# Eight-head graph attention: three buffers for turned exponentials, x parked in DRAM, attention and scaling one tile step later

**Profile.** One profiled execution on the slowest core, in us unless ns is written; L12 is line 12 of the kernel. 1 busy time (PEld: TensorE's weight loads), 2 busy tenths in 40 slices (PEclk: granted clock), 3 DMA queues, 4 the chain that ended last, 5 costly groups with the idle time before them and its releaser, 6 DMA issues. The chain is left out here.

```text
span 3138.6 us, 55707 instructions
## 1 busy us (share of the span) xinstructions
PE 2562.4 (82%) x14130; PEld 1266.1 (40%) x14130; DVE 2494.1 (79%) x4175; ACT 2306.8 (73%) x3003; POOL 2029.7 (65%) x1120
## 2 busy tenths in 40 slices
PE   6856666666848999999999999999996887695785
PEld 4411111111434555555555555555553554353231
DVE  5689999999677888888888888888885898434895
ACT  1578888888548888888888888888885776221664
POOL 2379999999637777777777777777774001101786
PEclk9989999999959999999999999999998999796898
DMA  6187787878329999999999999999996000001000
GB/s 197 43 197 210 210 209 207 209 207 211 91 37 181 182 183 184 183 183 183 184 183 183 184 183 182 182 184 183 183 184 113 1 0 1 29 1 45 7 4 27
DMA packets 1147508, 435.36 MB, mean 139 GB/s; under 512 B 1106608, under 2 KB 1109808, under 8 KB 1146288
## 3 DMA queue, kind: packets, MB, share of 16 engines
q1 hardware_dynamic: 1147440, 434.52, 65.4%
HBM read 155.43 MB, written 6.29 MB: 52 GB/s over the span
## 5 line engine op out<-in xcount | busy, mean ns | idle before, releaser
L1364 POOL TENSOR_TENSOR Ln<-Z,Hn 128x1024 f16<-128x1024 f32 x512 | 1093.3, 2135 | 352.9 <-ACT Hn L1524 351.4
L1573 DVE CUSTOM_DVE_ANT_0 Z<-psS,neg 128x1024 f32<-128x1024 f32 x512 | 625.3, 1221 | 179.8 <-PE psS L1409 153.9
L1514 ACT ACTIVATE Z<-Z,nb,TS 128x1024 f32<-128x1024 f32 x512 | 630.5, 1232 | 129.6 <-DVE nb L1583 128.2
L845 POOL TENSOR_TENSOR X<-elu,cc 128x1024 f32<-128x1024 f32 x256 | 601.8, 2373 | 50.0 <-DVE elu L905 25.7
L1524 ACT ACTIVATE Hn<-Z 128x1024 f16<-128x1024 f32 x512 | 541.2, 1057 | 55.9 <-ACT Z L1514 42.3
L1409 PE MATMUL psS<-XT,GT 128*128 (+1 forms) x2048 | 530.5, 382 | 3.8 <-DVE mx L1573 1.6
L1425 PE MATMUL psAtt<-EH,XP 128*128 128x512 f16 x1024 | 391.6, 382 | 62.1 <-DMA EL<-Ln 60.7
L1426 PE MATMUL psAtt<-EL,XP 128*128 128x512 f16 x1024 | 391.0, 382 | 0.0
L926 ACT ACTIVATE elu<-v,aggP 128x1024 f32<-128x1024 f32 x256 | 294.0, 1149 | 77.6 <-DVE v L897 73.1
L860 PE MATMUL psB<-BS,SEL 128*128 (+1 forms) x512 | 162.4, 400 | 219.0 <-DVE v L897 212.2
L897 DVE SCALAR_TENSOR_TENSOR v<-hT,aggP,psB 128x1024 f32<-128x1024 f32 x256 | 325.5, 1271 | 12.5 <-PE psB L860 11.9
(11 more groups left out here) (341 smaller groups left out, 4444.9 us busy)
## 6 DMA issues: line engine op xcount, KB each, us to landing
cc<-coef_rows SPq DMA_DIRECT2D x512, 256.0 KB, 4.1
EH<-Hn SPq DMA_TRANSPOSE x512, 3.3
EL<-Ln SPq DMA_TRANSPOSE x512, 3.3
adjT<-in_adjT SPq DMA_DIRECT2D x4, 1024.0 KB, 12.1
adjn<-in_adj SPq DMA_DIRECT2D x8, 512.0 KB, 5.9
X<-in_x SPq DMA_DIRECT2D x2, 2048.0 KB, 9.8
gP<-in_xT SPq DMA_DIRECT2D x8, 256.0 KB, 5.3
adjT<-adjH SPq DMA_DIRECT2D x1, 2048.0 KB
```

The lines of the kernel that those rows point to most:

```text
L845: pool.tensor_tensor(out=y[:, k, :], in0=el[:, k, :], in1=cc[:, k, :], op=ALU.mult)\
L1364: pool.tensor_tensor(out=Ln[:, r, :], in0=Z[:, r, :], in1=Hn[:, r, :], op=ALU.subtract)\
L1514: act.activation(Z[:, r, :], Z[:, r, :], ACT.Exp, bias=nb[:, r:r + 1], scale=TS[q][:, 0:1], accum_out=rs[q][:, t:t + 1]).then_inc(S["exps" ...
L1573: dve.tensor_tensor_reduce(out=Z[:, r, :], in0=psS[t % 2][:, :], in1=neg[:, t, :], scale=1.0, scalar=LOWEST, op0=ALU.add, op1=ALU.max, acc ...
```

**Old kernel.**

- median of three runs: 3141.8 us (3138.12 to 3143.94)
- the profiled execution: 3140.36 us, its span 3138.6 us
- 1400 to 2200 us: mask passes: 280, so 22.86 us for eight
- 1550 to 1750 us: TensorE, VectorE, ScalarE, GpSimd busy: 190.74, 168.72, 175.45, 152.83 us of 200
- the same: DMA share: 0.96, 183 GB/s
- DMA transposes at the stage's end: issued at 2384.63, 2386.01, 2387.39, 2388.77 us
- mean of one: mask 1221 ns (+83 to read its maximum), bias 214: VectorE
- copy of sums Rs 681, scaling OT 686, g_low 688: VectorE
- exponential 1232 ns (+187 to read its sum), high part 1057, relu 670: ScalarE
- low part 2136 ns: GpSimd
- x in from DRAM, 2048 KB, issue to landing: 9.8 us
- preparation of the layer: begins at 888.49 us, last work at 919.11 us

**Reference program.**

```python
def gat_layer(x, graph, W, b):
    h = x @ W
    s = jnp.einsum('bnd,bmd->bnm', h, h) * graph
    s = jnp.where(s == 0.0, NEG_INF, s)
    a = jax.nn.softmax(s, axis=2)
    return jnp.einsum('bnm,bmd->bnd', a, h) + b
heads = jax.vmap(lambda W, b: gat_layer(flow_x, graph, W, b))(Wh, bh)
x = jax.nn.leaky_relu(cat, negative_slope=0.01)      # cat: the 8 heads side by side
out = gat_layer(x, graph, W_out, b_out)
return jax.nn.leaky_relu(out, negative_slope=0.01)
```

**Modification.** EH and EL get a third buffer, taken in turn by half after half, so the loop's body holds six units instead of two, and the DMA queue waits for the attention three halves back. The space comes from Z, which now lies in the buffer of x; x is written to DRAM during the preparation and read back in the first block of the output layer. The attention of half 0 goes from steps 6 and 7 to step 7 and step 0 of the next unit, that of half 1 from steps 2 and 3 to steps 3 and 4. The scaling goes from steps 0 and 4 to steps 1 and 5. The product with W stays in steps 2 and 6, the relu in 2 and 6, and the product with W_out in 4 and 0.

```diff
@@ l1_prepare @@
+            @block.sync
+            def _(sp):
+                sp.dma_start(st["x_parked"].rearrange("p (t b f) -> p t b f", b=B, f=D), X[:, :, :, :]).then_inc(parked, 16)
+                sp.wait_ge(parked, 16)
@@ l1_heads @@
-        Z = m.sb("Z1", [P, RING, N])
+        Z = st["Z"]
-        EH = [m.sb(f"EH{k}", [P, NT, HALF], F16) for k in range(2)]
-        EL = [m.sb(f"EL{k}", [P, NT, HALF], F16) for k in range(2)]
+        EH = [m.sb(f"EH{k}", [P, NT, HALF], F16) for k in range(3)]
+        EL = [m.sb(f"EL{k}", [P, NT, HALF], F16) for k in range(3)]
...
-            with eng.Fori(1, U // 2 - 1) as i:
-                unit(2 * i, 0)
-                unit(2 * i + 1, 1)
-            unit(U - 2, 0)
-            unit(U - 1, 1, last=True)
+            with eng.Fori(0, (U - 4) // 6) as i:
+                for k in range(6):
+                    unit(6 * i + 2 + k, (k + 2) % 6)
+            unit(U - 2, (U - 2) % 6)
+            unit(U - 1, (U - 1) % 6, last=True)
+
+        def turned_into(k, half):
+            return (2 * k + half) % 3
@@ l1_heads, sync: turn @@
-                    if r == 0 and not (first and half == 0):
-                        if not first:
-                            sp.wait_ge(S["o_ps"], 2 * u + half - 1)
-                            apart(sp, c)
+                    to = turned_into(k, half)
+                    if r == 0 and not first and not (second and half == 0):
+                        sp.wait_ge(S["o_ps"], 2 * u + half - 2)
+                        apart(sp, c)
...
@@ l1_heads, tensor: behind and unit @@
-                    if t == 0 and not second:
-                        times_wout(2 * u - 3, q)
+                    if t == 0:
+                        if not second:
+                            times_wout(2 * u - 3, q)
+                        attend(u - 1, (k - 1) % 6, 0, 4)
                     if t == 1:
                         spread_sums(2 * u - 1)
                     if t == 2:
                         times_w(u - 1, 1 - q, 0, second)
+                    if t == 3:
                         turned(u - 1, 1)
-                        attend(u - 1, 1, 0)
-                    if t == 3:
-                        attend(u - 1, 1, 4)
+                        attend(u - 1, (k - 1) % 6, 1, 0)
                     if t == 4:
                         times_wout(2 * u - 2, 1 - q)
+                        attend(u - 1, (k - 1) % 6, 1, 4)
                     if t == 6:
                         times_w(u - 1, 1 - q, 1)
...
-                        if t == 6:
+                        if t == 7:
                             turned(u, 0, first)
-                            attend(u, 0, 0)
-                        if t == 7:
-                            attend(u, 0, 4)
+                            attend(u, k, 0, 0)
@@ l1_heads, vector: behind @@
-                    if t == 0:
+                    if t == 0 and not second:
+                        add_h2(2 * u - 3, u - 2, 1)
+                    if t == 1:
                         scale(2 * u - 2, second)
-                        if not second:
-                            add_h2(2 * u - 3, u - 2, 1)
-                    if t == 1:
                         copy_sums(2 * u - 1)
                     if t == 4:
+                        add_h2(2 * u - 2, u - 1, 0)
+                    if t == 5:
                         scale(2 * u - 1)
-                        add_h2(2 * u - 2, u - 1, 0)
@@ l1_output, first block @@
+            @block.sync
+            def _(sp):
+                sp.dma_start(X[:, :, :, :], x_parked.rearrange("p (t b f) -> p t b f", b=B, f=D)).then_inc(x_back, 16)
+                sp.wait_ge(x_back, 16)
@@ layer1 @@
+            st = dict(c, H2=H2, x_parked=x_parked, Z=X[:, :, :, :].rearrange("p (k t) b f -> p k (t b f)", k=4),
...
```

More of the change, by code:

```diff
@@ L1179, in l1_prepare @@
         psX = [m.ps(f"psX{i}", [P, N], F16) for i in range(2)]
+        parked = m.sem("l1p_parked")
         S = {k: m.sem("l1p_" + k) for k in ("x_hi", "x_lo", "m_ps", "m_abs", "m_max", "pow2", "inv", "scale", "ms",
@@ L1336, in _, with turn, unit @@
             def _(sp):
-                def turn(u, t, first=False):
+                def turn(u, k, t, first=False, second=False):
                     g, half, r = NT * u + t, t // 4, t % 4
-                    if r == 0 and not (first and half == 0):
-                        if not first:
-                            sp.wait_ge(S["o_ps"], 2 * u + half - 1)
-                            apart(sp, c)
+                    to = turned_into(k, half)
+                    if r == 0 and not first and not (second and half == 0):
+                        sp.wait_ge(S["o_ps"], 2 * u + half - 2)
+                        apart(sp, c)
                     sp.wait_ge(S["hi"], g + 1)
                     apart(sp, c)
-                    sp.dma_start_transpose(EH[half][:, :, cols(r)], Hn[:, r, :]).then_inc(hi_turned[r], 16)
+                    sp.dma_start_transpose(EH[to][:, :, cols(r)], Hn[:, r, :]).then_inc(hi_turned[r], 16)
                     sp.wait_ge(S["lo"], g + 1)
                     apart(sp, c)
-                    sp.dma_start_transpose(EL[half][:, :, cols(r)], Ln[:, r, :]).then_inc(lo_turned[r], 16)
-                def unit(u, q, first=False, second=False, last=False):
+                    sp.dma_start_transpose(EL[to][:, :, cols(r)], Ln[:, r, :]).then_inc(lo_turned[r], 16)
+                def unit(u, k, first=False, second=False, last=False):
+                    q = k % 2
                     for t in range(NT):
-                        turn(u, t, first)
+                        turn(u, k, t, first, second)
                 phases(sp, unit)
@@ L1419, in turned, with attend @@
                         pe.wait_ge(lo_turned[r], 16 * (2 * u + half + 1))
-                def attend(u, half, j0):
+                def attend(u, k, half, j0):
                     b, _ = bh(u)
+                    e = turned_into(k, half)
                     for j in range(j0, j0 + 4):
-                        pe.matmul(psA[:, :], XP[:, j, b, :], EH[half][:, j, :], start=(j == 0), stop=False)
-                        last = pe.matmul(psA[:, :], XP[:, j, b, :], EL[half][:, j, :], start=False, stop=(j == NT - 1))
+                        pe.matmul(psA[:, :], XP[:, j, b, :], EH[e][:, j, :], start=(j == 0), stop=False)
+                        last = pe.matmul(psA[:, :], XP[:, j, b, :], EL[e][:, j, :], start=False, stop=(j == NT - 1))
                     if j0:
@@ L1456, in times_wout, with behind @@
                     last.then_inc(S["h2_ps"], 1)
-                def behind(u, q, t, first=False, second=False):
+                def behind(u, k, t, first=False, second=False):
+                    q = k % 2
                     if first:
                         return
-                    if t == 0 and not second:
-                        times_wout(2 * u - 3, q)
+                    if t == 0:
+                        if not second:
+                            times_wout(2 * u - 3, q)
+                        attend(u - 1, (k - 1) % 6, 0, 4)
                     if t == 1:
@@ L1484, in unit @@
                             scores(*new)
-                        behind(u, q, t, first, second)
+                        behind(u, k, t, first, second)
                         if not last:
@@ L1505, in _ @@
                 for t in range(NT):
-                    behind(U, 0, t)
+                    behind(U, U % 6, t)
                 times_wout(2 * U - 1, 1)
@@ L1669, in _, with l1_output @@
                 add_h2(2 * U - 1, U - 1, 1)
-def l1_output(nc, c, X, H2, bout):
+def l1_output(nc, c, X, H2, bout, x_parked):
     with ExitStack() as ctx:
@@ L1683, in l1_output @@
         with nc.Block() as block:
-            absd, part_max, all_max, step = (m.sem(k) for k in ("absd", "part_max", "all_max", "scale_step"))
+            absd, part_max, all_max, step, x_back = (m.sem(k) for k in ("absd", "part_max", "all_max", "scale_step", "x_back"))
+            @block.sync
+            def _(sp):
+                sp.dma_start(X[:, :, :, :], x_parked.rearrange("p (t b f) -> p t b f", b=B, f=D)).then_inc(x_back, 16)
+                sp.wait_ge(x_back, 16)
             @block.scalar
@@ L2019, in layer1 @@
         H2 = m.sb("H2", [P, NT, B, D])
+        x_parked = nc.dram_tensor("x_parked", [P, NT * B * D], F32).ap()
         with ExitStack() as inner:
             mi = Mem(nc, inner)
-            st = dict(c, H2=H2, XT1=mi.sb("XT1", [P, B, N], F16), XT2=mi.sb("XT2", [P, B, N], F16),
+            st = dict(c, H2=H2, x_parked=x_parked, Z=X[:, :, :, :].rearrange("p (k t) b f -> p k (t b f)", k=4), XT1=mi.sb("XT1", [P, B, N], F16), XT2=mi.sb("XT2", [P, B, N], F16),
                       XP=mi.sb("XP", [P, NT, B, 2 * D], F16), M12=mi.sb("M12", [P, HEADS, D], F16),
@@ L2026, in layer1 @@
             l1_heads(nc, c, st)
-        l1_output(nc, c, X, H2, w["l1"]["bout"])
+        l1_output(nc, c, X, H2, w["l1"]["bout"], x_parked)
```

**Effect.** Slower: a run takes 6.4% more time than it did.

The changed kernel takes 3342.59 us (median of 4 runs, 3340.33 to 3344.38) against 3141.91 us before. The ratio is 1.064, with a 95% interval of 1.0621 to 1.0658: 201 us slower. The profiled execution has a span of 3341.6 us.

The account below looks back on a forecast made before the run. No engine was taken as full; late scaling and relu would stretch the unit from 22.86 to 25.4 us, 2.5 us in each of some 62 units, 157 us, with x's load at most 9.8: forecast 3300 us, range 3170 to 3350.

Parts of the forecast that it names:

- The scaling would come 1.1 us too late for TensorE, twice a unit: Heads' stage, steps 1 and 5: OT ready 3.4 us after the scores begin, TensorE has 2.3 us of work, waits 1.1.
- The relu would come late as well, and the unit would take 25.4 us: Heads' stage: yr ready at 9.4 us; halves of 12.9 and 12.5 us make 25.4 a unit against 22.86.
- The 157 us: Whole heads' stage: 2.5 us lost in each of some 62 units.
- The forecast of 3300 us: Whole kernel: forecast time, range 3170 to 3350 us; chance of slower by over 0.2% was 0.78.
- The load of x would cost at most 9.8 us: Parking of x in DRAM: the store hides behind the preparation, the load back costs at most its 9.8 us.
- The other side: Scaling and relu still in time: unit falls to 22.1 us, kernel to 3092 us; chance of over 0.2% faster 0.17.
- The 1.38 us a transpose: Heads' stage: once the wait goes, transposes at 1.38 us each, read at the stage's end, set 22.1 us a unit.
- 0.85 us of waiting of TensorE a unit: Heads' stage before the change: of TensorE's 1.2 us wait, 0.85 ahead of attention matmuls, mostly for the last turned tile.
- the statement that no engine was full: Heads' stage before the change, 22.86 us a unit: no engine is full, TensorE waits about 1.2 us a unit.
- The third buffer takes the wait away: Heads' stage: third buffer and later attention remove TensorE's wait ahead of attention, 0.85 us a unit.

**Why the prediction was right in its direction and 43 us short.**

**What decided it: 142 us of chain, 68 us of loop body.** With attention and scaling one step later alone the kernel took 3283.42 us against 3141 us; with the body of six units alone 3209.27 us. The sum, 210 us, accounts for the 201 measured to within 9 us. With both the scaling moved ahead of the mask and the relu ahead of the exponential, the later attention alone took 3138.75 us, so its price was these two places in the order of VectorE and ScalarE: nothing of it was left. Nor was it the two buffers: with the new order alone the DMA queue stood for 2.2 to 2.4 us once a unit, as it would if it waited for the attention to free one, but with the attention as late and the two places mended it never stood for more than 0.8 us.

- *The scaling would come 1.1 us too late for TensorE, twice a unit.* Right. The changed kernel waited 67.7 us for the scaled output OT in 30.5 units, 1.1 us each time. The scaling stood behind the mask and bias of the same step, and its readers had not moved.
- *The relu would come late as well, and the unit would take 25.4 us.* Right. With the new order alone a unit took 25.3 us, and TensorE waited 0.6 us for each relu. The 157 us for it were 142.
- *The long body.* This term was missing from the sum, though the diff shows it: with the body of six units alone the kernel was 68 us slower, and six units took 7.6 us more. In the whole execution the two instruction queues moved 129 and 131 packets, where the body of two units left them at 34 each. That kernel runs at the pace of its DMA queue, and the loss is there: in 800 us 60 of 532 transposes took 1.45 to 2.81 us to issue, where before none took over 1.33, 43.8 us more in all (5.5 turns of 7.6 us are 42), 55 of the 60 within 1 us of a packet of instructions on one queue. In the changed kernel the DMA queue is not the pace; it stands for 4.0 to 5.6 us after each turn. There TensorE stood 2.2 to 2.3 us at a turn and then had a granted clock of about 0.5 for 7 to 11 us, and the body with the buffers cost 59 us more than the new order alone; how much of it is the standing, the clock or the transposes, no run separates. The Trainium skill, page "Runtime: NRT & Kernel Launch", section "Instruction fetch mechanics", says that a taken branch to a target outside the page window forces a DMA fetch of the target page before the engine goes on; the gap of 2.33 us at a turn, with three instruction packets in the 4 us around it, agrees with it. The forecast of 3300 us lacked this term, and 3342.6 us is inside its range for no reason that the prediction gave: that is luck.
- *The load of x would cost at most 9.8 us.* It added 2.9 us between the last sum of the heads and the first attention work of the output layer, since other work goes on during the load; the store hid behind the preparation.
- *The other side: if scaling and relu came in time, the unit would fall to the 22.1 us of the transposes, 3092 us.* Wrong. With both in time and the short body a unit took 22.86 us, as before, and the kernel 3138.75 us. The 1.38 us a transpose were read at the stage's end; in the steady loop they are issued at 1.33 to 1.52 us, once in 32 at 1.63 and once at 2.0, 1.43 on average. The transposes already set the pace of the kernel before: between two issues the queue stood for 0.1 to 0.4 us, 0.77 at the longest. Its 0.85 us of waiting of TensorE a unit was not lost time to be won but the effect of that pace: with the new order mended TensorE waited more for turned tiles (62.8 us in 800 instead of 28.9), and GpSimd and ScalarE waited for the transposes as well, in the same time. So the statement that no engine was full was true of the compute engines and missed the queue.
- *The third buffer takes the wait away.* It did nothing visible: buffers, parking and long body without the later attention took 3215.99 us, against 3209.27 us for the body alone. With the new order alone, and only two buffers, the wait for turned tiles was gone as well, in a unit that had become longer. Nor did the buffer help once the scaling and the relu were in time: with it, the parking and the long body that kernel took 3217.12 us, without them 3138.75. A third buffer with a short body was not run.

The 2.0 us distance in the queue belongs to the loop's turn: with a body of two units it comes 17 times in 800 us, every 45.8 us, and with the body of six alone the same standing of 0.74 us comes six times, every 144 to 146 us.

**What to carry to other kernels.**

In a loop where each engine follows a fixed order, moving a producer one step later moves every reader behind it: write down from the timeline when the reader on the next engine comes to it, and move the small steps (a scaling, a relu) ahead of the long ones of the same step. Before buying a buffer with a longer loop body, count the body: six units instead of two cost 68 us here with nothing else changed, and the buffer brought no time back. And when a mechanism gives the right number, look whether it lies on the path: TensorE's standing and slow clock at a turn were worth 7.8 us by estimate and the loss was 7.6, but the queue that set the pace lost it in slow transposes all through the body. When a wait of 1 us a unit goes away and the time stays, look for the queue whose issues are evenly spaced in both kernels.

**What the runs showed of the hardware.**

- Of two orders of the same work, the one with less waiting of TensorE was slower. With the scaling moved ahead of the mask in the changed kernel, TensorE's waits over 800 us fell from 119.5 to 103.6 us, but single waits grew to 1.4 to 1.9 us, and after one of 1.47 us the granted clock was 0.57 of full over the next 4 us; the mean over the stage fell to 0.91, and the kernel took 3399.22 us instead of 3342.59. In the kernel with only the long body a wait of 1.93 us left the clock at 1.00. So a wait of that length may cost its own time or several times as much.
- DMA transposes were slower beside instruction fetches. With the body of six units alone, 54 of 56 packets of about 16 KB on one instruction queue fell within 1 us of a transpose whose issue took 1.45 to 2.81 us instead of 1.25, and the longest landing was 6.6 us instead of 3.6. This is a coincidence in one trace of 800 us, not a separate experiment.
- At a turn of the long body TensorE stands for 2.2 to 2.8 us and then has a granted clock of about 0.5, that is 1.2 GHz, for part of the next 4 to 8 us with the long body alone and 7 to 11 us in the changed kernel. Where the DMA queue set the pace, this did not make the queue wait.
- From the start of four score matmuls (0.87 us of work) to the start of a VectorE mask that waits for them pass 1.25 to 1.35 us in most cases, before and in the changed kernel (1600 to 1760 us, at full clock).
